# Graph-attention block on one core: evaluations, maxima and flag sums in another order

**Profile.** How to read it: one execution, slowest core, us unless ns; L and a number is a source line. 1 busy time by engine, 2 the same in 40 slices (tenths; PEclk the granted TensorE clock), 3 DMA queues, 4 the chain that set the end, 5 groups by cost and what they waited for, 6 DMA issues and landing times.

```text
span 1703.7 us, 13768 instructions
## 1 busy us (share of the span) xinstructions
PE 1162.7 (68%) x4548; PEld 807.7 (47%) x4548; DVE 1281.3 (75%) x2044; ACT 556.2 (33%) x1220; POOL 221.1 (13%) x145
## 2 busy tenths in 40 slices
PE   4788794996848999505875487419502629888887
PEld 2456573675536444203442344215402527777776
DVE  2798878777861899189797889889895366877876
ACT  3455343452212526902754275401100120111111
POOL 0000101100101002000100111011103111432320
PEclk9899897997969999856988698759856769999999
DMA  4023011011000102100110011000200000212211
GB/s 149 25 93 119 16 69 59 24 65 68 10 4 15 48 31 93 62 0 1 41 52 32 1 43 51 31 0 25 75 0 22 1 1 1 78 58 83 79 59 37
DMA packets 22567, 73.23 MB, mean 43 GB/s; under 512 B 2864, under 2 KB 10992, under 8 KB 16336
## 3 DMA queue, kind: packets, MB, share of 16 engines
q1 hardware_dynamic: 16192, 60.86, 10.1%
q10 hardware_dynamic: 4608, 6.29, 1.0%
q0 software_dynamic: 1680, 5.12, 0.9%
HBM read 63.87 MB, written 8.39 MB: 42 GB/s over the span
## 4 chain that ended last, share of the span: by engine, by line
DVE 45%; PE 25%; ACT 13%; issue 12%; POOL 2%; DVEq 1%; DMA 1%; ACTq 0%; POOLq 0%
PE pM L1240 20%; DVE junk L816 8%; ACT u L514 8%; DVE low L896 5%; DVE low L856 3%; DVE top L858 3%; PE pL L1240 3%; DVE gz L1197 3%; DVE em L898 3%; DVE ew L1181 2%; DVE nmax L794 2%; DVE em L885 2%; ACT ew L692 2%; PE pM L1350 2%; DVE ew L1212 1%
## 5 line engine op out<-in xcount | busy, mean ns | idle before, releaser
L1350 PE MATMUL pM<-ident,em 128*128 128x128 f32 x448 | 67.4, 300 | 324.2 <-DVE dinv L1057 322.4
L1240 PE MATMUL pM<-g,adjb 128*128 128x512 f32 x512 | 222.9, 592 | 0.5 <-ACT g L581 0.5
L1350 PEld LDWEIGHTS pM<-ident,em 128*128 128x128 f32 x448 | 58.5, 155 | 340.3 <-DVE dinv L1057 330.2
L549 ACT ACTIVATE emt<-pM 128x512 f32<-128x512 f32 x128 | 70.5, 595 | 442.4 <-PE pM L1350 442.3
L816 DVE SCALAR_TENSOR_TENSOR junk<-ew,cur 128x2048 uint8<-128x2048 f32 x88 | 203.9, 2371 | 5.3 <-issue 4.5
L1240 PE MATMUL pM<-r,emt 128*128 128x256 f32 x512 | 129.2, 409 | 36.8 <-ACT emt L549 36.8
L1240 PEld LDWEIGHTS pM<-g,adjb 128*128 128x128 f32 x512 | 97.1, 190 | 117.7 <-issue 115.8
L1240 PEld LDWEIGHTS pM<-r,emt 128*128 128x128 f32 x512 | 103.6, 207 | 59.8 <-ACT ta L571 26.8
L1240 PE MATMUL pM<-g,em 128*128 128x257 f32 x512 | 115.5, 382 | 14.8 <-DVE em L1188 14.8
L1240 PE MATMUL pM<-xc,emt 128*128 128x256 f32 x512 | 123.2, 395 | 3.4 <-ACT emt L549 2.4
L1240 PE MATMUL pM<-xc,adjb 128*128 128x257 f32 x512 | 119.9, 388 | 7.7 <-ACT ew L491 5.3
(11 more groups left out here) (279 smaller groups left out, 2036.4 us busy)
## 6 DMA issues: line engine op xcount, KB each, us to landing
adjb<-in_adjt SPq DMA_DIRECT2D x48, 1024.0 KB, 4.8
pu_spill<-pub ACTq DMA_DIRECT2D x16, 256.0 KB, 2.2
pub<-pu_spill SPq DMA_DIRECT2D x16, 256.0 KB, 5.1
r<-in_x SPq DMA_DIRECT2D x1, 2048.0 KB, 8.6
z_spill<-aux POOLq DMA_DIRECT2D x16, 128.0 KB, 2.1
xc<-z_spill POOLq DMA_DIRECT2D x1, 2048.0 KB, 9.7
g<-in_x SPq DMA_DIRECT2D x1, 2048.0 KB, 11.2
out_x<-ew ACTq DMA_DIRECT2D x16, 128.0 KB, 1.7
```

Of the source, the lines that this page charges most:

```text
L549: act.activation(emt[:, 4 * c:4 * c + 4, :], pT[1 - c % 2][:, :], ACT.Copy).then_inc(s_et, 1)
L1240: return pe.matmul(out, lhs, rhs, start=(k == 0), stop=(k == n - 1))
L1350: ins = pe.transpose(pT[1 - c % 2][:, m * P:(m + 1) * P], columns(em_of(T), T, i), ident[:, :])
```

**Starting point.**

| | before |
|---|---|
| median of three runs | 1709.4 us (1705.2 to 1710.11) |
| profiled execution, its own time | 1705.48 us |
| its span | 1703.7 us |
| PE / DVE busy | 1162.7 us (68%) / 1281.3 us (75%) |
| ACT / POOL busy | 556.2 us (33%) / 221.1 us (13%) |
| mean granted TensorE clock | 0.867 |
| chain that ended last | DVE 45%, PE 25%, ACT 13%, issue 12%, POOL 2% |

**Computes.**

```python
def _adj_from_feats(Xa, W1, W2, W3):
    logits = (Xa @ W1) @ W2 @ (Xa @ W3).T / TAU
    idx = jnp.argsort(-logits, axis=1)
    csum = jnp.cumsum(jax.nn.softmax(jnp.take_along_axis(logits, idx, axis=1), axis=1), axis=1)
    k_i = jnp.sum(csum < P_NUC, axis=1) + 1
    keep = ...                       # the k_i largest of each row
    return jax.nn.softmax(jnp.where(keep, logits, -jnp.inf), axis=1)
for s in range(STEPS):               # 2 steps
    A = _adj_from_feats(Xa, W1, W2, W3)
    Xf, Xb, Xa = Rf @ Xf, Rb @ Xb, A @ Xa
    Z = Z + (Xf @ U1[s] + Xb @ U2[s] + Xa @ U3[s])
...                                  # layer norm with gamma, beta; then a second layer on the result
```

**Change tried.** Four things move, and no arithmetic changes. On ScalarE, half of a tile's eight evaluations come before `a_scaled` instead of all behind it, and at the start of the second step the evaluations are spread among the scalings and exponentials. On VectorE, in the second step, the row maximum of tiles T+4 and T+6 (the first and third of the next group) is taken ahead of `check_pair` instead of behind the probe round that follows it. On GpSimd the last flag sum moves ahead of the weight loads and of the addition of beta. That addition is split into two halves, which go behind two of the tail's `z_a`; VectorE waits for both.

```diff
--- before.py
+++ after.py
@@ -415,7 +415,7 @@
             pool.wait_ge(s_zld, 16)
             for j in range(LEAD):
                 z_s(j)
-            for k in range(NP - 1):
+            for k in range(NP):
                 any_flag(NP + k)
                 if k < NP - 2:
                     if k > 0:
@@ -433,11 +433,13 @@
                              (bab[:, 0:1], ba_d.partition_broadcast(P)), (bab[:, 1:2], bb_d.partition_broadcast(P))]:
                 pool.dma_start(dst, src).then_inc(s_l1w, 16)
             pool.wait_ge(s_x2, 16)
-            pool.tensor_tensor(x_again, x_again, beta[:, :].rearrange("p (a n) -> p a n", a=1).to_broadcast([P, NT, D]),
-                               ALU.add).then_inc(s_xb2, 1)
-            any_flag(2 * NP - 1)
             for u in range(NT - 5, NT):
                 z_a(u)
+                if u in (NT - 4, NT - 3):
+                    h = (u - NT + 4) * NT // 2
+                    pool.tensor_tensor(x_again[:, h:h + NT // 2, :], x_again[:, h:h + NT // 2, :],
+                                       beta[:, :].rearrange("p (a n) -> p a n", a=1).to_broadcast([P, NT // 2, D]),
+                                       ALU.add).then_inc(s_xb2, 1)
 
             rsqrt_guess(1)
             rsqrt_guess(2)
@@ -665,20 +667,28 @@
                     exps(NT + G4)
 
             exps(NT + G4 + 1)
+            evals(NT + G4, 0, EVALS)
             s_scaled(0)
             exps(NT + G4 + 2)
+            evals(NT + G4 + 1, 0, EVALS)
             s_scaled(1)
+            evals(NT + G4 + 2, 0, EVALS // 2)
             exps(NT + G4 + 3)
-            for t in range(LEAD - G4, LEAD):
-                s_scaled(t)
-                evals(NT + G4 + t - (LEAD - G4), 0, EVALS)
+            s_scaled(2)
+            evals(NT + G4 + 2, EVALS // 2, EVALS)
+            evals(NT + G4 + 3, 0, EVALS // 2)
+            s_scaled(3)
+            evals(NT + G4 + 3, EVALS // 2, EVALS)
+            s_scaled(4)
+            s_scaled(5)
             for u in range(NT):
                 kept_columns(NT + u, 0, 4)
                 if u + 2 * G4 < NT:
                     exps(NT + u + 2 * G4)
+                    evals(NT + u + 2 * G4, 0, EVALS // 2)
                 a_scaled(u)
                 if u + 2 * G4 < NT:
-                    evals(NT + u + 2 * G4, 0, EVALS)
+                    evals(NT + u + 2 * G4, EVALS // 2, EVALS)
                 if u + LEAD < NT:
                     s_scaled(u + LEAD)
 
@@ -1103,11 +1113,13 @@
                         else:
                             drop_ties(T - G4 + 2 * h, main)
                             drop_ties(T - G4 + 2 * h + 1, main)
+                            if more:
+                                row_max(T + G4 + 2 * h)
                             check_pair(s, k + h)
                         release_pair(s, k + h)
                         if s == 1:
                             probe_round(s, T, half * h)
-                        if more:
+                        elif more:
                             row_max(T + G4 + 2 * h)
                         elif s == 0 and h == 1:
                             qk_low(1, 0, qk_banks[0])
@@ -1149,7 +1161,7 @@
                 link(ins)
 
             norm(1, z, centre)
-            dve.wait_ge(s_xb2, 1)
+            dve.wait_ge(s_xb2, 2)
             for t in range(NT):
                 ins = dve.scalar_tensor_tensor(z[:, t, :], z[:, t, :], rstd[:, t:t + 1], x_again[:, t, :], ALU.mult, ALU.add)
             link(ins)
```

**Outcome.** New time over old: 0.9527, so faster.

The changed kernel took 1627.05 us (1624.63 to 1628.79), the kernel before 1707.7 us beside it. The ratio is 0.9527 (95% interval 0.9506 to 0.9548), so the change is worth 80.6 us, where 38 us were forecast.

The account below looks back on a forecast made before the run. VectorE was taken to bound the second step and one GpSimd queue to hold up the tail. Middle 18 us plus tail 22 us made 40 us, 38 us expected: 1671 us, between 1660 and 1688 us.

Parts of the forecast that it names:

- VectorE's idle time in the second step: Second step: VectorE bounds the kernel but idles for ScalarE's evaluations at two groups, `first_guess` waiting 13.8 us in two places.
- The split of the evaluations: ScalarE's loop, second step: tiles hardly shorten; only each group's last tile gains, its last evaluation ending 5 to 8 us sooner.
- The earlier maximum: VectorE, second step: the exponential follows its copies, saving 7.09 us of wait less 2.8 us later release, some 4 us per group.
- The tail: GpSimd's queue at the end of the second step: late `z_a` starts 21.8 us sooner and all that follows moves with it.
- The sum: Whole kernel: 18 us in the middle plus 22 us at the end make 40 us, of which 38 us are expected.
- The case for the other side: Second step: flag sums cancel the tail's gain, delayed releases leave both waits: about 1729 us; chance of slower 0.03.

**Why the prediction was wrong.**

The change took 80.6 us off (ratio 0.9527, 0.9506 to 0.9548), and 38 us were forecast. The main cause of the difference is a wait of 37.4 us that the prediction never looked at.

**VectorE's idle time in the second step: wrong, and the main cause.** VectorE searches the step's four groups (0 to 3) one after the other; from group 1 on the search starts from ScalarE's evaluations. The prediction said that VectorE stands idle for them at two groups, 13.8 us in all. It had read the waits from 900 us on; the second step's searches begin at 563.54 us. Over the whole step the same wait was 51.1 us in three places, and the longest, 37.36 us, lay ahead of group 1, at 723.93 us. So the part of the change that spreads the evaluations over the start of the second step got no term in the sum. With that part alone the kernel took 1674.55 us against 1704.76 us, ratio 0.9831 (0.9809 to 0.9854), 28.8 us less, and the wait was gone. With everything but that part it was 45.9 us faster (ratio 0.9731, 0.9713 to 0.9748), with the wait of 37.3 us back, so beside the others the part is worth 34.7 us. That is most of the 42.6 us by which the forecast was short.

The mechanism is order, not work. ScalarE ran its evaluations behind the scalings of TensorE's adjacency product, for the first two of which it stood idle 15.61 and 14.05 us, and only after all four exponentials. Evaluations of tiles that were ready long before now fill that idle time: the first begins at 609.04 us instead of 658.05 us, the last at 680.66 us instead of 721.72 us, and VectorE arrives at 686.77 us to find them done.

**Why this part gives 29 to 35 us and not 37.** When it stands alone, 31.7 us of the 37.3 us are left when VectorE releases its first pair of tiles. VectorE now has its flags ready while GpSimd is still at additions to z ahead of the flag sum, and waited 7.78 us for that sum, 3.45 us before. Those additions also take longer beside VectorE. GpSimd in this stretch, before and in the changed kernel:

```profile
708.09 1.35 POOL L386 TENSOR_TENSOR xc<-xc,tz 128x256 f32<-128x256 f32 x2 [15.06 <-ACT tz L541]
737.99 1.30 POOL L370 PARTITION_ALL_REDUCE flagi<-flags  x1 [28.55 <-issue]
```

```profile
706.44 6.25 POOL L386 TENSOR_TENSOR xc<-xc,tz 128x256 f32<-128x256 f32 x2 [11.84 <-ACT tz L543]
718.94 0.49 POOL L370 PARTITION_ALL_REDUCE flagi<-flags  x1 [6.25 <-issue]
```

Before, VectorE stood idle while the last pair of additions to z ran, and it took 1.35 us; in the changed kernel VectorE was dropping ties at that time, and the same pair took 6.25 us (5.88 us with this part alone, 4.5 us more than before, about the 4.3 us by which the wait grew). That the two engines get in each other's way there is read from these times; no run separates them. The Trainium skill's page "SBUF — State Buffer", in "Who interferes with whom", says that a VectorE instruction with two inputs in SBUF contends with a GpSimd instruction that reads it; the 1.35 and 6.25 us agree with that.

**The split of the evaluations: the mechanism was right.** The prediction said that it hardly shortens a tile, because the other four evaluations run beside TensorE's product, and that the group's last tile gains up to 8 us. With only the loop's evaluations split the kernel was 8.7 us faster (ratio 0.9949, 0.9931 to 0.9966); VectorE's wait for evaluations ahead of group 2 fell from 8.93 to 3.20 us.

**The earlier maximum: the size was right, its way only in part.** The prediction gave the row maximum ahead of the check some 4 us for each group, off the waits for evaluations, and a few us of mask waits. Alone it gave 10.7 us (ratio 0.9937, 0.9916 to 0.9959), but the wait for evaluations ahead of group 2 hardly fell (8.93 to 8.13 us), since VectorE itself came there 2.6 us sooner; the masks' wait for TensorE fell from 12.3 to 7.4 us. Split and maximum together were put at 18 us. In the kernel with all parts but the start's order tiles 12 and 13 were released 17.0 us earlier, counted from the beginning of group 1: both waits for evaluations were gone, as forecast.

**The tail: the term was under-sized.** The prediction moved the first late addition to z, which held ScalarE and through it TensorE, from the end of GpSimd's queue to where the addition of beta had stood, 21.8 us, and let all that follows move along unchanged. Counted from the release of tiles 12 and 13, the last two that are released together, it came 22.2 us sooner (12.27 us behind it instead of 34.43 us). But the whole tail, from that release to the last addition, shrank by 28.0 us, from 70.8 to 42.8 us. GpSimd and ScalarE in the tail of the changed kernel:

```profile
1223.68 5.86 POOL L370 PARTITION_ALL_REDUCE flagi<-flags  x2 [56.48 <-DVEq L1039]
...
1258.22 0.62 POOL L392 TENSOR_TENSOR xc<-xc,ta 128x256 f32<-128x256 f32 x1 [7.16 <-issue]
1259.51 1.49 POOL L392 TENSOR_TENSOR xc<-xc,ta 128x256 f32<-128x256 f32 x1 [0.67 <-ACT ta L573]
1260.97 8.66 POOL L440 TENSOR_TENSOR g<-g,beta 128x2048 f32<-128x2048 f32 x1
...
1288.70 0.64 POOL L392 TENSOR_TENSOR xc<-xc,ta 128x256 f32<-128x256 f32 x1 [9.03 <-ACT ta L573]
```

```profile
1258.96 0.47 ACT L573 ACTIVATE ta<-pM,dinv 128x256 f32<-128x256 f32 x1 [4.86 <-POOL xc L392]
```

The first late addition took 0.62 us, in a gap of VectorE; before, it took 3.49 us while VectorE dropped ties, so 2.9 us came on top. The other 3.0 us are TensorE's. Its first product behind the wait, before and after:

```profile
1335.87 6.71 PE L1240 MATMUL pM<-r,emt 128*128 128x256 f32 x16 [26.54 <-ACT emt L549]
...
1343.71 3.72 PE L1240 MATMUL pM<-r,emt 128*128 128x256 f32 x16 [0.25 <-ACT emt L549]
```

```profile
1260.07 3.69 PE L1252 MATMUL pM<-r,emt 128*128 128x256 f32 x16 [1.80 <-ACT emt L551]
...
1264.88 3.72 PE L1252 MATMUL pM<-r,emt 128*128 128x256 f32 x16 [0.25 <-ACT emt L551]
```

The stretches of these two products, before and after (stretch, us, PE busy (x), granted clock, DMA share, GB/s):

```profile
1335.80:1342.60 6.80, 6.73 (x18) 0.54 0.01 2
```

```profile
1260.00:1263.80 3.80, 3.73 (x18) 1.00 0.02 4
```

Before, TensorE had waited 26.54 us and the granted clock was 0.54 over the 6.71 us of that product, near its lower level of 1.2 GHz; after, it had waited 1.80 us, the clock was 1.00 (2.4 GHz), and the product took 3.69 us. These 2.9 and 3.0 us are what the tail's term left out. With GpSimd's tail alone changed the kernel was 24.0 us faster (ratio 0.9859, 0.984 to 0.9878), and the stretch was 27.9 us shorter. The same early flag sum freed VectorE too: ahead of the release of tile 14 it had waited 22.22 us, after it 3.66 us. The halves of the addition of beta were not free: they took 8.66 and 6.58 us where the whole had taken 8.79 us, but neither delayed the last addition to z.

**The sum.** At the last addition to z the four parts alone gain 30.3, 10.2, 10.5 and 28.5 us in the traces, 79.5 us; together they gain 79.0 us. They nearly add up, by two effects that cancel: the split and the maximum share some of their waits (17.0 us together, 20.0 us alone, at the release of tiles 12 and 13), and the start's order keeps 34.0 us instead of 30.1 us when the others are in. The times of whole kernels do not add up: 28.8, 8.7, 10.7 and 24.0 us are 72.2 us, 8.4 us short of 80.6 us. In the traces the kernels with one part lose time behind the last addition, where each took 2.5 to 3.7 us more than the kernel before at a lower granted clock (0.85 to 0.88 instead of 0.95 around the second layer's projections). Why the clock differed stays open.

**The case for the other side** was that two flag sums would hold GpSimd past the release, and that the delayed releases would leave the waits as they were. The releases did come later by the 2.3 us of the maximum (the first pair's at 95.8 us instead of 93.5 us from the beginning of group 1, with the maximum alone; 2.8 us had been allowed), but that kernel was still 10.7 us faster, and the two flag sums, 5.86 us from 1223.68 us on, were done 16 us ahead of the release of tiles 12 and 13 at 1245.95 us.

**What to carry to other kernels.**

Read the waits of an engine over the whole of the stage that a change touches before sizing any part of it: here the one wait in the unread stretch, 37.4 us, was larger than the two that were read, 13.8 us. An engine that works in program order can hold ready work behind a wait for something else, as ScalarE did here in idle times of 15.61 and 14.05 us; moving the work ahead of the wait filled them, and the idle time of the engine that needs the work bounds the gain. When a long wait goes, look also at what ran slowly just behind it, and at which wait stands next in line.

**What was not expected of the hardware.**

Two flag sums in a row on GpSimd took 5.86 us together. In the kernel before, one sum in the tail was surrounded by 5.82 us of idle time ahead of it and 6.70 us behind it, for which the profile shows no releaser. The first of the two sums in a row still started 6.1 us behind its pair's last flag instruction (1217.38 to 1217.54 us, then 1223.68 us), hidden in a time when GpSimd had nothing else to do; the second followed it with no idle time between, though it took 4.46 us itself where the change to the tail stood alone, and single sums took 0.49 to 1.53 us. The Trainium skill's page "GPSIMD Engine Reference", in "Instruction dispatch", says that the first call of a freshly loaded routine pays about 6 us that the profile does not show; the 5.82 and 6.1 us would agree, but no run here shows that a load is what they are.
